# Stage 3's statistics and weights issued earlier on VectorE, and the last step's x added by GpSimd instead of by a DMA

### What does this kernel compute?

```python
x = x + conv(ln_c(x))          # spectral gate on a 1x1 convolution
t = tokens(x)
t = t + ffn(ln_t(t))           # a router picks 4607 tokens for the two-layer GELU

# conv:  Q = Wq @ |inverse FFT of the masked FFT| + bq;  V = Wv @ ln_c(x) + bv
#        gate = max of Q over groups of rows;            result V * (1 + gate)
# ffn:   weights = ln_t(t) @ wr + br; idx = top_k(weights); y = (gelu(sel @ w1 + b1) @ w2 + b2) * weight
#        processed = zeros.at[idx].set(y);  result processed + ln_t(t)
```

### What does the change do?

In VectorE's step k, all three thirds of step k-1 are now gated, summed over and finished (`statistics`, `moments3`) in the same step, before the last `query_max`, and the first `router_sum` of step k-1 stands between the two halves of that `query_max`; the rest of the weighing follows at the start of step k+1. Before, the last third's statistics and the whole weighing of k-1 stood in step k+1, and two of them between the last `query_max` and the gate. The waits on x being added move with them: `x1_in[0]` is waited for after `query_max(k, 0)`, and `x1_in[1]` and `x1_in[2]` in the middle of `query_max(k, 1)`.

ScalarE's `sd_of(k - 2)` goes from b = 1 to b = 0. For the last step, x is loaded ahead into a part of `vabs`, and GpSimd adds it to the gated rows with three tensor operations in place of three accumulating DMAs.

```diff
 # SyncE, after load_inv(3, 2)
+            for b in range(THIRDS):
+                sp.dma_start(vabs[:, b, STEPS - 1, :], x_v[b, STEPS - 1]).then_inc(xl_in, 16)
 # GpSimd, after add_x(STEPS - 2, 2)
+            pool.wait_ge(xl_in, 16 * THIRDS)
             for b in range(THIRDS):
-                add_x(STEPS - 1, b)
+                pool.wait_ge(s3_gated, THIRDS * (STEPS - 1) + b + 1)
+                r = rows[:, b, TPC * (STEPS - 1):TPC * STEPS, 0:C]
+                pool.tensor_tensor(r, r, vabs[:, b, STEPS - 1, :].rearrange("p (j n) -> p j n", j=TPC), ALU.add).then_inc(x1_last, 1)
 # ScalarE, stage3
-                    if base and b == 1:
+                    if base and b == 0:
                         sd_of(k - 2)
 # VectorE
-            def query_max(k, b, added=None):
+            def query_max(k, b, added=(), between=None):
                 for jj in range(2):
-                    if jj == 1 and added is not None:
-                        dve.wait_ge(x1_in[b - 1], added)
+                    if jj == 1:
+                        for third in added:
+                            dve.wait_ge(x1_in[third], 16 * k)
+                        if between is not None:
+                            between()
             def statistics(k, b, waited=False):
-                if not waited:
+                if isinstance(k, int) and k == STEPS - 1:
+                    dve.wait_ge(x1_last, b + 1)
+                elif not waited:
                     dve.wait_ge(x1_in[b], 16 * (k + 1))
-            def stage3(k, gate=True, value=True, weigh=True):
-
-                for b in range(THIRDS):
-                    if value and b < THIRDS - 1:
-                        apply_gate(k - 1, b + 1)
-                    if weigh and b == 0:
-                        statistics(k - 2, THIRDS - 1)
-                        moments3(k - 2)
-                    if weigh:
-                        if b == 1:
-                            tails(k - 2)
-                        router_sum(k - 2, b)
-                    query_max(k, b, added=16 * k if value and b > 0 else None)
-                    if value and b > 0:
-                        statistics(k - 1, b - 1, waited=True)
+            def stage3(k, value=True, weigh=True):
+
+                if value:
+                    apply_gate(k - 1, 1)
+                    apply_gate(k - 1, 2)
                 if weigh:
+                    router_sum(k - 2, 1)
+                    tails(k - 2)
+                query_max(k, 0)
+                if value:
+                    dve.wait_ge(x1_in[0], 16 * k)
+                if weigh:
+                    router_sum(k - 2, 2)
                     router(k - 2)
+                if value:
+                    statistics(k - 1, 0, waited=True)
+                query_max(k, 1, added=(1, 2) if value else ())
+                if value:
+                    statistics(k - 1, 1, waited=True)
+                    statistics(k - 1, 2, waited=True)
+                    moments3(k - 1)
+                query_max(k, 2, between=(lambda: router_sum(k - 1, 0)) if value else None)
...
                 gate_of(k)
                 apply_gate(k, 0)
 # VectorE, stage3_end
                 apply_gate(k, 1)
-                statistics(k - 1, THIRDS - 1)
                 apply_gate(k, 2)
-                moments3(k - 1)
-                router_sum(k - 1, 0)
+                router_sum(k - 1, 1)
                 tails(k - 1)
-                for b in range(1, THIRDS):
-                    router_sum(k - 1, b)
+                router_sum(k - 1, 2)
                 router(k - 1)
```

More of the change, by code:

```diff
@@ L316, in layer_kernel @@
         x1_in = [sem(f"x1_in{b}") for b in range(THIRDS)]
+        xl_in = sem("xl_in")
+        x1_last = sem("x1_last")
         s3_gated = sem("s3_gated")
```

### Where does the old version spend its time?

The page is one execution under the profiler, slowest core; times in us unless marked ns, Lnnn a source line. Parts: engine busy times, 40 slices in busy tenths (PEclk is TensorE's granted clock), DMA queues, the critical chain, the costliest instruction groups (busy, mean ns, idle before and its releaser), DMA issues.

```text
span 582.8 us, 8413 instructions
## 1 busy us (share of the span) xinstructions
PE 463.7 (80%) x2581; PEld 356.4 (61%) x2588; DVE 430.8 (74%) x1116; ACT 254.3 (44%) x402; POOL 190.5 (33%) x156
## 2 busy tenths in 40 slices
PE   1799989779999999991000067999999999999991
PEld 1687776554555545451000065798988989989891
DVE  5999998973155999999988848987667676776601
ACT  3799996664443666872533002423133132231300
POOL 3434446002353663562000016005144152351222
PEclk9999999998999999996555555999999999999996
DMA  8970000003145886786869703002021020110111
GB/s 284 301 246 0 0 0 1 1 1 90 34 82 103 145 209 186 130 193 158 196 211 397 294 9 101 1 1 64 15 70 45 28 74 20 54 58 17 37 37 36
DMA packets 33578, 57.27 MB, mean 98 GB/s; under 512 B 3206, under 2 KB 23948, under 8 KB 33420
## 3 DMA queue, kind: packets, MB, share of 16 engines
q1 hardware_dynamic: 20588, 37.93, 18.5%
q0 software_dynamic: 12960, 18.95, 16.3%
HBM read 33.14 MB, written 23.74 MB: 98 GB/s over the span
## 4 chain that ended last, share of the span: by engine, by line
PE 52%; DVE 25%; issue 9%; DMA 5%; ACT 3%; POOL 2%; DVEq 2%; SPq 1%; POOLq 0%; ACTq 0%
PE ps L1428 18%; PE ps L1436 16%; PE ps L1265 10%; DMA rows<-in_x 3%; DVE stats L784 3%; DVE vabs L853 3%; DVE ps L949 2%; DVE arena L972 2%; PE ps L1261 2%; PE ps L1396 2%; PE ps L1353 1%; PE ps L1352 1%; PE ps L1409 1%; DVE arena L1065 1%; DVE arena L1068 1%
## 5 line engine op out<-in xcount | busy, mean ns | idle before, releaser
L509 POOL DMA_INDIRECT got<-token_table,idx_get x36 | 37.1, 1030 | 178.6 <-DVE res L1198 98.3
L700 ACT ACTIVATE act_out<-ps,b_s 128x512 f32<-128x512 f32 x72 | 49.4, 688 | 91.0 <-PE ps L1428 91.0
L1265 PE MATMUL ps<-wq_s,arena 128*128 128x256 f32 x288 | 84.1, 414 | 0.7 <-ACT arena L644 0.7
L1436 PE MATMUL ps<-w_hi,hid_hi 128*128 128x256 f32 x288 | 81.4, 283 | 0.0
L1436 PE MATMUL ps<-w_lo,hid_hi 128*128 128x256 f32 x288 | 80.8, 281 | 0.0
L1436 PE MATMUL ps<-w_hi,hid_lo 128*128 128x256 f32 x288 | 80.8, 280 | 0.0
L1265 PE MATMUL ps<-wv_s,arena 128*128 128x256 f32 x288 | 68.6, 386 | 0.0
L486 POOL TENSOR_TENSOR arena<-arena 128x512 f32<-128x512 f32 x36 | 47.4, 1406 | 62.5 <-ACT arena L636 62.5
L1428 PE MATMUL ps<-ln_hi,w_hi 128*128 128x512 f32 x144 | 58.3, 405 | 1.2 <-ACT ln_hi L706 0.8
L1265 PEld LDWEIGHTS ps<-wq_s,arena 128*128 128x128 f32 x288 | 49.5, 192 | 14.6 <-ACT arena L644 1.8
L1428 PE MATMUL ps<-ln_lo,w_hi 128*128 128x512 f32 x144 | 58.0, 403 | 0.0
(11 more groups left out here) (182 smaller groups left out, 910.5 us busy)
## 6 DMA issues: line engine op xcount, KB each, us to landing
token_table<-rows SPq DMA_DIRECT2D x18, 520.0 KB, 3.7
rows<-in_x SPq DMA_DIRECT2D x18, 512.0 KB, 5.3
rows<-in_x POOLq DMA_DIRECT2D x18, 512.0 KB, 7.2
out_tokens<-vabs SPq DMA_DIRECT2D x18, 512.0 KB, 13.7
arena<-in_inv_basis SPq DMA_DIRECT2D x18, 256.0 KB, 2.8
w_raw<-in_w SPq DMA_DIRECT2D x2, 1024.0 KB, 6.8
arena<-in_fwd_basis SPq DMA_DIRECT2D x1, 1242.0 KB, 9.0
got<-token_table,idx_get POOLq DMA_INDIRECT x36, 2.8
```

Source lines behind the costliest of these rows:

```text
L509: pool.indirect_dma_start(got[b][:, j, :], None, table[:, :], bass.IndirectOffsetOnAxis(idx_get[:, b, j:j + 1].bitcast(u32), 0)).then_inc( ...
L700: act.activation(act_out[:, t % 4, :], ps[:, 2 + t % 2, :], ACT.Gelu_apprx_tanh, bias=b1_s[:, t:t + 1]).then_inc(s5_gelu, 1)
L1265: ins = pe.matmul(o, lhs[:, h * CHUNK + j * P:h * CHUNK + (j + 1) * P], w[:, h, :], start=bias is None and h == 0, stop=h == HALVES - 1)
L1436: ins = pe.matmul(o, x[b][:, t, js], w[:, t, :], start=t == 0 and x is hid_hi and w is w2_hi, stop=last)
```

### What were the times without the change?

| what | value |
|---|---|
| profiled execution's own time; its span | 584.81 us; 582.8 us |
| TensorE, VectorE, ScalarE, GpSimd busy | 463.7, 430.8, 254.3, 190.5 us |
| from 235 to 250 us: TensorE, VectorE busy | 14.85, 13.56 of 15.00 us; clock at 1.00 |
| start of `apply_gate(k, 0)`, k = 0 to 5 | 164.96, 186.39, 207.45, 228.45, 249.45, 269.55 us |
| one `query_max` reduce; four `bn_stats` | 0.69; 1.40 us |
| last stage-3 instruction begins; stage 4 begins | 293.98; 294.12 us |
| VectorE, from the last step's first `bn_stats` to stage 4 | 282.17 to 294.12 us |
| one add of 128x1024 f32 on GpSimd (line 468) | 2.37 us |
| landing of the 18 accumulating DMAs of x, median | 7.2 us |

### What was expected?

The prediction took a loop through the addition of x, 24.5 us a step, to bound stage 3 in place of TensorE. Its terms: 582.4 + 17.7 - 4.0 + 2 = 598 us, range 588 to 605.

### Did it help?

New time over old: 1.0254, so slower.

The changed kernel took 598.87 us (median of 4 runs, 597.83 to 608.19) against 583.69 us before: ratio 1.0254, 95% interval 1.0203 to 1.0305. It is slower, near the 598 us that was forecast. The two profiled spans are 596.2 and 582.8 us.

What follows compares the result with a forecast made beforehand.

Steps and rivals of the forecast that it cites:

- What bounded the step before: Stage 3 before the change: TensorE, busy 14.85 of 15 us, bounds the 21.0 us step; VectorE never waits for x.
- The loop of 15.0 us to the landing and 9.5 us behind it, 24.5 us in all: Stage 3 step: third x lands 15.0 us after the gating, VectorE's remaining work takes 9.5; a 24.5 us loop.
- Five steps, +17.7 us: Stage 3: five steps between gatings cost 122.3 us where they took 104.6 before, so 17.7 us more.
- Two us for stores and prefetch: Stage 3: table stores and the prefetched x meet the third addition's DMA in some steps; 2 us allowed.
- The end 4.0 us shorter: Last gating to stage 4, 24.6 us before: about 4.0 us less, as statistics and router no longer follow that gating.
- The way to the other side: Stage 3: third x lands before VectorE waits; step keeps TensorE's 20.4 us, time about 576; faster by over 1%: 0.07.

### Why was the prediction right?

The main cause is the wait for x, which the change put into the step that produces it. VectorE gates the three thirds, GpSimd issues the additions of x behind its other work, and VectorE cannot finish the step, and so cannot make the next gate, before the third addition has landed. With the same order of VectorE's instructions but no x added in steps 0 to 4, the kernel took 577.6 us and a step 20.2 to 20.5 us, where the changed kernel took 598.9 us and 24.1 to 26.6 us a step. With only the last third's statistics, the moments and one router sum put back behind the next gating (and ScalarE's root with them), it took 584.2 us, no different from before. And with the last step's x not loaded ahead, leaving out the last third's x in steps 0 to 4 took the five steps from 122.30 to 106.62 us.

- **What bounded the step before**, TensorE, as the prediction read it: VectorE waited 13.1 us for TensorE over the five steps and never for x.
- **The loop of 15.0 us to the landing and 9.5 us behind it, 24.5 us in all**: in the step from 239.04 us VectorE went on 16.28 us after the gating began, which is 15.1 after the end of the first third's gating (1.2 us), and it began the next gating 8.15 us later, 9.35 with that third's gating. That is 24.43 us. In the other four steps the wait ended 15.9 to 18.4 us after the gating began, latest in the step in which the prefetched x was loaded. The time behind the landing was 7.98 to 8.15 us in all 15 steps of three kernels: the changed one, the one without the prefetch, and one in which GpSimd issued the third addition ahead of a pair of its sums. The landing set the step in each of them.
- **Five steps, +17.7 us**: without the prefetch the five distances sum to 122.30 us, against 104.59 before, so +17.7 us.
- **Two us for stores and prefetch**: the prefetch, x of the last step loaded ahead, cost 2.15 us (124.45 against 122.30). The table stores, which the prediction named beside it, showed no cost of their own: the later steps, which have them, stayed at 24.1 to 24.4 us. The two us were an allowance without a working, so that they came out is luck.
- **The end 4.0 us shorter**: it was 4.28 (24.57 to 20.29). GpSimd's three adds ended at 296.06 us, when VectorE came to them. It took both parts of the change: with the new order but accumulating DMAs the end was 24.02 us, and with GpSimd's adds but the last third's statistics, moments and router sum put back it was 24.55. The terms as measured, 17.7 + 2.15 - 4.28, give +15.6 us; the time rose by 15.2.
- **What the prediction left out**: VectorE also waits for the first third's x, 8.4 us in four waits and 2.9 in one. This cost nothing in the sum, as that wait lies ahead of the one that sets the step. It shows only once the third is out of the way: without the prefetch, steps of 20.8 to 21.9 us with the first two thirds waited for, and 20.2 to 20.5 us with none.
- **The way to the other side**, 576 us if only the third x landed in time: this condition was too weak, as the first third's wait stays. 577.6 us was reached with no x added at all in steps 0 to 4. With the third's x alone left out, and no prefetch, the five steps took 106.62 us against 104.59 before, and the kernel 588.3 us, no different from before.

TensorE's granted clock is not the cause: VectorE waited only 1.2 us for TensorE in the five steps. In the changed kernel the clock was 1.00, 0.81, 0.86, 1.00 and 0.77 in them (first column the stretch; the clock is the third figure from the right):

```profile
163.00:188.00 25.00, 25.00 (x97) 13.38 (x97) 14.40 (x38) 11.26 (x15) 11.50 (x9) 1.00 0.58 106
188.00:215.00 27.00, 23.68 (x74) 11.44 (x73) 19.79 (x67) 12.84 (x21) 11.20 (x9) 0.81 0.67 154
215.00:239.00 24.00, 22.61 (x75) 11.36 (x74) 19.40 (x64) 13.79 (x23) 11.19 (x9) 0.86 0.67 147
239.00:263.00 24.00, 23.65 (x91) 12.53 (x92) 19.15 (x63) 16.78 (x29) 11.22 (x9) 1.00 0.83 219
263.00:288.00 25.00, 17.43 (x49) 8.95 (x47) 19.95 (x67) 11.88 (x23) 8.72 (x7) 0.77 0.59 127
```

The steps at 1.00 took 25.13 and 24.43 us, those at 0.86 and 0.77 took 24.07 and 24.26; the one at 0.81, with the prefetch in it, took 26.56.

What stays open is why the additions of x land as late as they do beside each other: issued some 3.9 us earlier after the gating, the third ended VectorE's wait 1.1, 1.3, 0.2 and 1.5 us sooner in four steps and 0.3 us later in the one with the prefetch.

### What carries over to other kernels?

When work moves nearer to its producer, look up when its input lands, not when it is issued, and add up what the consuming engine still has in its own list behind that landing until it releases the next producer: if the two together are longer than the step, they are the new step. The Trainium skill, DMA: Bandwidth & Descriptors, section Rules for kernel authors, says to issue a DMA early, compute, and wait on its semaphore late; the trace agrees, as taking the third's statistics one step later again removed 14.7 us (598.9 to 584.2). A wait that an engine meets without idling is slack that a reordering can use up, and the waits in the profile before listed none of it: there was no wait for x among them.

### What was not expected of the hardware?

- TensorE's granted clock fell after short gaps, and stayed down for very different times. With x left out for the last third alone, TensorE idled 1.15 us between 218 and 222 us, and its granted clock was 0.50 until 241 us, with TensorE busy all the time from 222 us; that step took 28.1 us, where with the prefetch also gone, and the clock at 1.00 throughout, it took 21.9. In the changed kernel TensorE idled 1.39 us in the same stretch, and the clock was back after 228 us (TensorE's busy us are the second figure, the clock the third from the right):

```profile
218.00:220.00 2.00, 1.29 (x5) 0.28 (x3) 2.00 (x10) 0.42 (x1) 2.00 (x3) 1.00 0.81 126
220.00:222.00 2.00, 1.32 (x4) 0.59 (x4) 1.75 (x11) 1.51 (x3) 1.91 (x2) 0.91 1.08 167
226.00:228.00 2.00, 2.00 (x6) 1.04 (x5) 1.96 (x6) 0.14 (x1) 0.01 (x1) 0.50 0.67 79
228.00:230.00 2.00, 2.00 (x9) 0.81 (x7) 0.00 (x0) 0.03 (x1) 0.00 (x0) 0.88 1.14 176
```

In the launch with x left out for the last third, 0.94 us of idle between 270 and 274 us left the clock at 1.00. What decides whether the clock falls, and for how long, stays open. The Trainium skill, TensorE: Matmul & The Clock Gate, Part 1, has two states of this clock, 1.2 and 2.4 GHz; the trace agrees, with 0.50 and 1.00 on either side of the change.

- Accumulating DMAs of 512 KB each gained little from being issued closer together. In the changed kernel the third, issued some 4.7 us behind the second, landed 6.3 us after its issue in the step from 239 us (5.9 to 8.4 us over the five steps); issued 0.7 us behind the second, it took 9.9 us in the step from 240 us (8.4 to 12.6).
